# Attention products on values in zeroed columns, a merged middle stage and reordered rounds in a two-layer decoder

**Profile.** One profiled execution on the slowest core, in us unless ns is written; L12 is line 12 of the kernel. 1 busy time (PEld: TensorE's weight loads), 2 busy tenths in 40 slices (PEclk: granted clock), 3 DMA queues, 4 the chain that ended last, 5 costly groups with the idle time before them and its releaser, 6 DMA issues. The chain is left out here.

```text
span 1159.6 us, 20050 instructions
## 1 busy us (share of the span) xinstructions
PE 909.8 (78%) x7409; PEld 738.2 (64%) x7409; DVE 748.4 (65%) x2192; ACT 528.1 (46%) x1391; POOL 310.3 (27%) x393
## 2 busy tenths in 40 slices
PE   0798887887886535675996269899999999999997
PEld 0465555555555434675664157788888888888886
DVE  0578888888886577765112334666778787777643
ACT  0244444444443312331332134566667677767753
POOL 1323233233231000370000313333334344222210
PEclk9999999999998555697999555678989899999978
DMA  9100000000000072046111100021222222111123
GB/s 302 55 2 1 2 1 2 1 2 1 2 1 1 1 234 75 4 108 148 43 35 36 17 5 6 6 43 42 47 61 59 53 50 46 40 42 41 40 56 72
DMA packets 35461, 51.62 MB, mean 45 GB/s; under 512 B 5104, under 2 KB 25974, under 8 KB 33060
## 3 DMA queue, kind: packets, MB, share of 16 engines
q1 hardware_dynamic: 29624, 43.39, 14.8%
q0 software_dynamic: 2048, 2.78, 1.4%
q10 hardware_dynamic: 3692, 4.17, 1.2%
HBM read 42.76 MB, written 8.98 MB: 45 GB/s over the span
## 5 line engine op out<-in xcount | busy, mean ns | idle before, releaser
L435 POOL TENSOR_TENSOR work<-work,table 128x1 f32<-128x1 f32 x144 | 83.9, 586 | 295.3 <-DVE work L430 295.3
L521 POOL TENSOR_TENSOR work<-work 128x512 f32<-128x512 f32 x64 | 80.9, 1270 | 214.6 <-DVE work L790 214.6
L1779 PE MATMUL bank<-work,early 128*128 128x128 f32 x512 | 74.4, 293 | 20.6 <-ACT work L1920 20.2
L1779 PEld LDWEIGHTS bank<-work,early 128*128 128x128 f32 x512 | 68.1, 207 | 24.6 <-ACT work L1920 23.9
L554 PE MATMUL bank<-early,work 128*128 128x512 f32 x128 | 72.1, 656 | 11.1 <-DVE work L446 10.0
L1929 ACT ACTIVATE work<-bank,vec 128x128 f32<-128x128 f32 x256 | 72.0, 414 | 3.2 <-PE bank L1779 3.2
L1487 PE MATMUL bank<-work 128*128 128x34 f32 x512 | 71.3, 305 | 1.6 <-ACT work L481 1.6
L1802 PE MATMUL bank<-early,work 128*128 128x128 f32 x512 | 71.0, 286 | 1.4 <-DVE work L2073 1.4
L1487 PEld LDWEIGHTS bank<-work 128*128 128x128 f32 x512 | 69.8, 222 | 3.3 <-issue 2.3
L475 PE MATMUL bank<-table,work 128*128 128x128 f32 x384 | 55.8, 293 | 18.2 <-ACT work L1863 14.2
L1802 PEld LDWEIGHTS bank<-early,work 128*128 128x128 f32 x512 | 64.9, 200 | 3.0 <-DVE work L2073 1.6
(11 more groups left out here) (315 smaller groups left out, 2278.4 us busy)
## 6 DMA issues: line engine op xcount, KB each, us to landing
work<-cw_rows SPq DMA_DIRECT2D x32, 256.0 KB
small<-cw_rows SPq DMA_DIRECT2D x32, 256.0 KB, 4.8
work<-in_L_ffn_ew SPq DMA_DIRECT2D x2, 2048.0 KB, 11.5
x_slots<-work SPq DMA_DIRECT2D x1, 2560.0 KB, 10.3
work<-in_itok_BxS SPq DMA_DIRECT2D x10, 256.0 KB
early<-in_itok_BxS SPq DMA_DIRECT2D x10, 256.0 KB, 5.8
y_slots<-work SPq DMA_DIRECT2D x16, 128.0 KB, 1.8
early<-in_L_attn_W_qkv ACTq DMA_DIRECT2D x1, 1536.0 KB
```

The costliest lines, as they stand in the source:

```text
L435: pool.tensor_tensor(b.rstd, b.ve, k.minus_half, ALU.pow).then_inc(rstd_ready, 1)
L521: pool.tensor_tensor(q.ra[:, w], q.ra[:, w], q.rb[:, w], ALU.add).then_inc(s.roped, 1)
L1779: mm = pe.matmul(x.bank[1 + q % 2][:, m * P:(m + 1) * P], k.w1_exp1[:, w], x.x5T, start=True, stop=True)
```

**Starting point.**

| what | value |
|---|---|
| median of 3 runs | 1164.66 us (1155.33 to 1176.64) |
| the profiled execution's own time | 1161.38 us |
| its span | 1159.6 us |
| TensorE (PE) busy | 909.8 us, 78% |
| VectorE (DVE) busy | 748.4 us, 65% |
| ScalarE (ACT) busy | 528.1 us, 46% |
| GpSimd (POOL) busy | 310.3 us, 27% |

**Computes.**

```python
# layer 0
x = ln(x + attn0(x))          # 16 heads of 64, rotary, causal, two output matrices
x = ln(x + xattn0(x, ctx))    # one head of 128
x = ln(x + moe0(x))           # 16 experts of 256 hidden, top 2, capacity-limited, plus 2 shared experts:
#   match = topi == expert; wm = where(assigned, w_tok, -inf); vals, idx = top_k(wm, 320)
#   y = swiglu(flat[idx], w1, w3, w2) * vals;  out = zeros.at[idx].add(y) + mean of the shared experts
# layer 1
x = ln(x + block1(x))         # pre-norm block: 16 heads of 8, rotary, causal; gelu feed-forward of 512
x = ln(x + xattn1(x, ctx))    # 16 heads of 8, scores plus a bias from equal ids of query and key tokens:
#   s = Q K^T / sqrt(8) + B_struct;  out = softmax(s) V;  out @ Wo.T + bo
x = ln(x + moe1(x))           # 64 experts of 32 hidden, top 8, plus 2 shared experts; all computed densely
```

**Modification.** In the first rounds the score products of the two sequences go to different banks and to swapped halves of the output rows, two vector operations replace three at the residual, and the lists of all engines are in a new order with new lags. Dispatch, experts and start stage become one block, `middle`: the shared experts of the first six tiles are spread over the 18 search steps, one third of a tile to a step; the other ten follow during the scatter; the tokens come back in four pieces of four experts; the bias is built beside the experts, one part for each; the first gathers are issued in the same block, and the wait for layer 1's expert weights moves to their first use. In the second rounds the probabilities are normalised before they are transposed (a sum and a reciprocal on VectorE, the scaling on GpSimd), and 32 products of 64 keys, 32 columns and 64 queries replace the 8 products and the 2 folding products; each head's 8 value columns stand in a stride of 40, with zeros between, so that four heads add up in one 32-row group. The lists of the second rounds are in a new order too. The cut diff:

```diff
-    def q_scores(Q_, half):
-        if not half:
-            pe.wait_ge(s.qkT_done, 4 * Q_.n)
-        for m in range(4 * half, 4 * half + 4):
+    def q_scores(Q_):
+        pe.wait_ge(s.qkT_done, 4 * Q_.n)
+        for m in range(PAIRS):
             for seq in range(2):
                 for h in range(2):
                     rows, toks = slice(h * 64, h * 64 + 64), slice(m * P + seq * SEQ, m * P + seq * SEQ + SEQ)
-                    at = m % 4 * P + seq * SEQ
-                    mm = pe.matmul(q.bank[HALF_BANKS[half]][rows, at:at + SEQ], q.qkT[rows, toks],
+                    at = (h ^ seq) * 64
+                    mm = pe.matmul(q.bank[HALF_BANKS[seq]][at:at + 64, m * SEQ:(m + 1) * SEQ], q.qkT[rows, toks],
...
-                                   p.pT[keys, m * P + h * SEQ:m * P + (h + 1) * SEQ], start=True, stop=True)
+                                   p.pT[keys, m * P + (h ^ seq) * SEQ:m * P + (h ^ seq) * SEQ + SEQ],
+                                   start=True, stop=True)
...
-        link(normed(dve, p, P_, p.y, p.bank[1][:, 0:P], s.rstd_a))
-        link(dve.tensor_tensor(p.y, p.y, k.gamma[:, :], ALU.mult))
-        link(dve.tensor_tensor(p.y, p.y, P_.tile(k.x_all), ALU.add))
+        link(dve.scalar_tensor_tensor(p.y, p.bank[1][:, 0:P], p.mv[:, 0:1], k.gamma[:, :], ALU.subtract, ALU.mult))
+        dve.wait_ge(s.rstd_a, P_.n)
+        link(dve.scalar_tensor_tensor(p.y, p.y, p.rstd, P_.tile(k.x_all), ALU.mult, ALU.add))
...
+EARLY = 2 * RADIX_STEPS // 3
+PIECES = 3
+CHUNK = 4
...
-            for g in range(BIAS_GROUPS):
-                if g >= 2:
-                    sp.wait_ge(s.bias_done, g - 1)
-                load_ids(sp, k, s, keys, g)
-            sp.wait_ge(s.bias_done, BIAS_GROUPS - 1)
+            load_ids(sp, k, s, keys, 0)
             sp.wait_ge(k.scattered, 16 * 2 * TILES)
-            for j in range(ROWS0):
-                sp.dma_start(tokens[:, :, j, :], rows[:, j * P:(j + 1) * P, :].rearrange("e p d -> p e d"))\
-                  .then_inc(s.x_loaded, 16)
-            sp.dma_start(tokens[0:REST0, :, ROWS0, :], rows[:, ROWS0 * P:, :].rearrange("e p d -> p e d"))\
-              .then_inc(s.x_loaded, 16)
+            for n in range(E0 // CHUNK):
+                e = slice(n * CHUNK, (n + 1) * CHUNK)
+                for j in range(ROWS0):
+                    sp.dma_start(tokens[:, e, j, :], rows[e, j * P:(j + 1) * P, :].rearrange("e p d -> p e d"))\
+                      .then_inc(s.x_in[n], 16)
+                sp.dma_start(tokens[0:REST0, e, ROWS0, :], rows[e, ROWS0 * P:, :].rearrange("e p d -> p e d"))\
+                  .then_inc(s.x_in[n], 16)
+            sp.wait_ge(k.r_done, TILES)
+            load_ids(sp, k, s, keys, 1)
+            for e in range(E0):
+                sp.wait_ge(s.y_done, e + 1)
+                sp.dma_start(y_rows[e, 0:ROWS0 * P, :].rearrange("(j p) d -> p j d", p=P), tokens[:, e, 0:ROWS0, :])\
+                  .then_inc(k.y_stored, 16)
+                sp.dma_start(y_rows[e, ROWS0 * P:, :], tokens[0:REST0, e, ROWS0, :]).then_inc(k.y_stored, 16)
+                if e in (BIAS_PARTS, 2 * BIAS_PARTS):
+                    sp.wait_ge(s.bias_done, e // BIAS_PARTS)
+                    load_ids(sp, k, s, keys, e // BIAS_PARTS + 1)
             sp.wait_ge(s.bias_done, BIAS_GROUPS)
             for dst, src in early:
                 sp.dma_start(dst, src).then_inc(k.early_in, 16)
...
-            pool.wait_ge(k.scattered, 16 * 2 * TILES)
+            pool.wait_ge(k.y_stored, 16 * 2 * E0)
+            for tile in range(2):
+                gather_experts(pool, k, second_buffers(k)[0], tile)
...
+                    step = first + i
+                    tile, part = step // PIECES, step % PIECES
+                    if step < TILES:
+                        context_turned(step)
+                    if part < 2:
+                        shared_hidden(pe, k, s, shared[tile % LANES], tile, part)
+                    else:
+                        shared_turned(pe, k, s, tile + 1)
+                        if tile:
+                            shared_outputs(pe, k, s, shared[(tile - 1) % LANES], tile - 1)
+                    if step < TILES:
+                        context_keys_values(step)
...
+            for i in range(EARLY - 1, TILES):
+                if i + 1 < TILES:
+                    for part in range(2):
+                        shared_hidden(pe, k, s, shared[(i + 1) % LANES], i + 1, part)
+                if i + 2 < TILES:
+                    shared_turned(pe, k, s, i + 2)
+                shared_outputs(pe, k, s, shared[i % LANES], i)
...
+                if e % CHUNK == 0:
+                    pe.wait_ge(s.x_in[e // CHUNK], 16 * (ROWS0 + 1))
...
+                    tile, part = (first + i) // PIECES, (first + i) % PIECES
+                    if part == 0 and tile >= 2:
+                        shared_residual(dve, k, tile - 2)
+                    if part == 2:
+                        shared_gate(dve, k, s, shared[tile % LANES], tile)
...
+            shared_residual(dve, k, EARLY - 2)
+            for i in range(EARLY, TILES):
+                shared_gate(dve, k, s, shared[i % LANES], i)
+                shared_residual(dve, k, i - 1)
+            shared_residual(dve, k, TILES - 1)
...
+                dve.tensor_tensor(b.g[:, CAP:], b.s1[:, CAP:], b.bank[0][:, 0:CAP], ALU.mult).then_inc(s.g_e, 1)
+                structural_bias(dve, link, k, keys, e // BIAS_PARTS, e % BIAS_PARTS, s)
+            dve.wait_ge(k.y_stored, 16 * 2 * E0)
+            a, d, f, n, x = second_buffers(k)
+            for b in (d, n):
+                dve.memset(b.values, 0.0)
...
+def own_values(values):
+    return values.rearrange("p (n w) -> p n w", w=STRIDE)[:, :, 0:HD1]
 def narrow_outputs(pe, b, run, sems):
     pe.wait_ge(sems.values_done, run.n)
     pe.wait_ge(sems.pT_done, 2 * run.n)
-    for g in range(PAIRS):
-        w = slice(g * 2 * BLOCK, (g + 1) * 2 * BLOCK)
-        mm = pe.matmul(b.bank[0][:, w], b.pT[:, g * P:(g + 1) * P], b.blocks[:, w], start=True, stop=True)
+    for h in range(4):
+        for r in range(4):
+            for seq in range(2):
+                keys, at = slice(seq * SEQ, (seq + 1) * SEQ), 4 * STRIDE * r + 32 * h
+                mm = pe.matmul(b.bank[seq][32 * r:32 * r + 32, 0:SEQ], b.values[keys, at:at + 32],
+                               b.pT[keys, (4 * r + h) * SEQ:(4 * r + h + 1) * SEQ], start=(h == 0), stop=(h == 3))
     mm.then_inc(sems.o_ps, 1)
-def own_outputs(dve, link, b, run, sems):
-    dve.wait_ge(sems.o_ps, run.n)
-    out = b.bank[0][:, 0:PAIRS * 2 * BLOCK]
-    link(dve.reciprocal(b.rsum, out.rearrange("p (n w) -> p n w", w=BLOCK)[:, :, 2 * HD1]))
-    if run.u:
-        dve.wait_ge(sems.oT_ps, run.u)
-    for c in range(2):
-        rows = slice(c * SEQ, (c + 1) * SEQ)
-        own = b.own[rows, :].rearrange("p (b g n) -> p g b n", b=2, n=2 * HD1)[:, :, :, c * HD1:(c + 1) * HD1]
-        src = own_block(out, rows)[:, :, :, c * HD1:(c + 1) * HD1]
-        rs = b.rsum[rows, :].rearrange("p (g b) -> p g b", b=2).unsqueeze(3).to_broadcast([SEQ, PAIRS, 2, HD1])
-        ins = dve.tensor_tensor(own, src, rs, ALU.mult)
-    ins.then_inc(sems.own_done, 1)
-def folded_outputs(pe, k, b, run, sems):
-    pe.wait_ge(sems.own_done, run.n)
+def keep_outputs(act, b, run, sems):
+    act.wait_ge(sems.o_ps, run.n)
     for seq in range(2):
-        mm = pe.matmul(b.bank[1][:, seq * SEQ:(seq + 1) * SEQ], b.own[:, seq * P:(seq + 1) * P], k.fold[:, :],
-                       start=True, stop=True)
-    mm.then_inc(sems.oT_ps, 1)
-def keep_outputs(act, b, run, sems):
-    act.wait_ge(sems.oT_ps, run.n)
-    act.activation(b.oT, b.bank[1][:, 0:P], ACT.Copy).then_inc(sems.oT_done, 1)
+        ins = act.activation(b.oT[:, seq * SEQ:(seq + 1) * SEQ], b.bank[seq][:, 0:SEQ], ACT.Copy)
+    ins.then_inc(sems.oT_done, 1)
...
+        pool.tensor_copy(own_values(n.values), cut(C_.tile(k.ctx_all[:, :]), HD1)).then_inc(s.E.values_done, 1)
...
+    def c_scaled(C_):
+        pool.wait_ge(s.E.rsum_done, C_.n)
+        scaled(pool, n, n.s, s.E)
+    def s_scaled(S_):
+        pool.wait_ge(s.D.rsum_done, S_.n)
+        scaled(pool, d, d.s, s.D)
...
+    def s_sums(S_):
+        row_sum(dve, link, d, d.s, S_, s.D).then_inc(s.D.rsum_done, 1)
```

More of the change, by code:

```diff
@@ L148, in decoder_kernel @@
         k = Buffers()
-        (k.ident, k.causal, k.cos0, k.sin0, k.nsin0, k.cos1, k.sin1, k.nsin1, k.own_head,
-         k.head_mask, k.pair_mask, k.seq_mask, k.same_expert, k.earlier_chunk, k.slot0, k.iota, k.minus_half, k.cap, k.steps) = [table[:, a:b] for a, b in TABLE.values()]
-        k.A, k.tables, k.fold_table, k.table = A, tables, fold_table, table
+        (k.causal, k.cos0, k.sin0, k.nsin0, k.cos1, k.sin1, k.nsin1, k.own_head,
+         k.head_mask, k.pair_mask, k.same_expert, k.earlier_chunk, k.slot0, k.iota, k.minus_half, k.cap, k.steps) = [table[:, a:b] for a, b in TABLE.values()]
+        k.A, k.tables, k.identity, k.table = A, tables, identity, table
```

(213 more changed lines are left out.)

482 lines of the change are left out of this document (167 added, 315 removed).

**Outcome.** The kernel now needs 6.4% less time.

The changed kernel takes 1083.71 us (median of 4 runs, 1075.14 to 1089.84) against 1159.99 us of the kernel before (median of 4 runs, one more than in the table of the kernel before), a ratio of 0.9357 (95% interval 0.9249 to 0.9464). The forecast was 1086 us. Its profiled execution took 1080.36 us, with a span of 1078.6 us.

The account below looks back on a forecast made before the run. The prediction took TensorE to bound the second rounds (148.49 of 160 us busy) and summed 1165 - 40 - 14 - 25 - 3 + 5 = 1088 us; it predicted 1086 us, between 1045 and 1130.

Parts of the forecast that it names:

- the first rounds: First rounds: score products on all four quadrants and one vector operation less save about 1 us a round, 14 us.
- the middle: Between first and second rounds: 25 us from experts starting earlier, some 3 from gathers, less some 5 for the search.
- the second rounds: Second rounds, taken as bound by TensorE: about 50 us freed there, 40 us counted as saved because VectorE comes close.
- The term for the new products: Second rounds' attention: 64 instructions with 64 moving columns take 1.2 to 1.5 us, freeing about 1.6 us a run.
- the step that failed: First rounds: a tile's scores, twice 32 instructions at 1.15 us, fall to 1.16 us on all four quadrants.
- experts that no longer wait for the bias: Middle: the scatter begins near 482 us, so experts can start near 527 instead of 553 us, saving 25 us.
- the gathers: End of the middle: issuing the gathers in one block gives some 3 us.
- the search of the capacity thresholds: Middle: the search steps, now with shared experts on them, give back some 5 us.
- The strongest way to the other side: Second rounds: non-overlapping 32-column products take 3.4 us a run, VectorE and GpSimd passes lengthen rounds, lists stall; near 1180 us.

**Why the prediction was right in total, and wrong in its parts.**

The forecast was 1086 us, and 1083.71 us was measured. The total is right by luck, because two misses of about 18 us cancelled: the first rounds gained 32 us where 14 were forecast, and the middle gained 5 where 23 were. The largest part of the gain, 40 of 81 us between the two traces, lies in the second rounds, where new products and new lists together shorten a round and keep TensorE at its full clock.

**The second rounds: the size right, the mechanism half.** 40 us were forecast, and 40.2 us came over 15 rounds, with 3.7 us more in what follows. This is the main cause of the measured gain: putting the old products of probabilities with values back alone made the kernel 1120.69 us, 37 us slower, and the mean of its 15 rounds 27.28 us, as before the change, against 24.62 us. The term for the new products was too high: they take 0.89 us an attention run, not 1.2 to 1.5, against 3.06 us for products and folding before. But that freed time didn't become shorter rounds by itself, as the forecast had it. At full clock a round fell only from 25.77 to 25.12 us, since VectorE is now busy 23.26 us of it, 2.5 us more than before. The forecast had counted 1.2 us more (1.2 less 0.6 in each of two attention runs); one short operation a round that waits out GpSimd's scaling adds some 1.6 us. Most of the rest is TensorE's clock: of its last ten rounds the kernel before ran seven at a mean granted clock of 0.83 to 0.94 and 27.3 to 30.3 us and three at 1.00 and 25.8 us, the changed one all ten at 1.00. The forecast didn't name the clock, so that 40 us came out is partly luck. And in the steady rounds it needs both halves of the change: the new products in the old lists took 1118.28 us, the old products in the new lists 1120.69 us. The forecast gave the new order of the lists no term at all.

**The first rounds: the step that failed.** The forecast said that score products (queries with keys) on all four quadrants of the array would shorten a tile by their 1.15 us, with a vector operation less, about 1 us a round and 14 us in all. The scores did fall from 2.3 to 1.16 us a tile. With the old lists kept, they and the shorter residual brought a round from 21.84 to 21.20 us, and the search started 14.3 us earlier. That this equals the 14 forecast is chance: a round gave 0.64 us and not 1, 10.0 us by the last tile's scores, and 4.3 us came in the draining of the lists behind them. Which of the two, placement or residual, gave the 0.64 us wasn't tried. But the new order took it on to 19.02 us and gave 18.0 us more, and in that order the old placement of the scores costs nothing: 19.02 us a round, 1080.68 us in all against 1083.71. So TensorE's time doesn't bind such a round; VectorE, busy 18.1 of 19.0 us, is the engine left that can. What the order removed was mainly idle time of VectorE, 2.6 us a round with the old lists (18.61 busy of 21.20) and 0.9 us with the new ones. The failed step is that the forecast took a round's gain from TensorE's freed time, though VectorE was the fuller engine there before the change too (18.99 busy us of 21.84, TensorE 17.77), and gave the order no term.

**The middle: right at its start, wrong behind it.** The forecast was 25 us from experts that no longer wait for the bias, 3 from the gathers, less 5 for the search of the capacity thresholds. The experts did start 20.0 us sooner after the scatter's first transfer: 47.7 us where the forecast had 45. It had them start at 553 us before the change, and they started at 549.2; from 540 to 560 us TensorE was busy for 10.25 us, not nearly idle, because they begin there. The search grew by 0.7 us in the trace compared here, but with the same instructions it took from 67.7 to 79.9 us in other traces, so the forecast's 5 us are neither shown nor refuted. But the experts stage, which I had left as long as it was, grew from 86.7 to 97.3 us: three conversions of ids on ScalarE, 2.7 us each, stand before an expert's silu passes, and TensorE waits for them. With one of five conversions left the stage took 89.4 us; what makes the other 2.7 us isn't shown. And the start of the second rounds grew by 3.8 us instead of shrinking by 3: between the first gather and the first projection the DMA share is 0.73 now and 0.18 before, since layer 1's expert weights are now issued 1.7 us ahead of the first gather and before were issued 96 us ahead of it. The first gather lands 7.9 us after its issue and not 3.1, and GpSimd waits 8.11 us behind its gathers where it waited 4.33 (the changed kernel first, then the kernel before):

```profile
608.12 0.57 POOL L427 TENSOR_TENSOR work<-work,table 128x1 f32<-128x1 f32 x1 [8.11 <-DVE work L422]
645.21 0.57 POOL L435 TENSOR_TENSOR work<-work,table 128x1 f32<-128x1 f32 x1 [4.33 <-DVE work L430]
```

That this traffic delays the gathers was read from the traces only, not tried. Nor was the middle as a whole put back alone: its 5 us are read from one trace on either side.

**The strongest way to the other side** was that products of 32 columns don't overlap and take 53 ns an instruction. They take 28.5 us for 2048 instructions, 14 ns each and 0.89 us a run, not 3.4. The Trainium skill, TensorE: Matmul & The Clock Gate, Part 3, says that matmuls on separate tiles of the array run concurrently; the trace agrees.

**What to carry to other kernels.**

Where engines walk fixed lists, count the idle time between the steps of one round as a term of its own: an order that removes it can be worth more than a cheaper operation, and a cheaper operation may be worth nothing without it. Work moved "beside" a stage should be checked against the engine whose passes stand between two steps of the bottleneck, not against its busy share. Read the granted clock round by round before taking a round's length as the cost of its work.

**What the runs showed of the hardware.**

**In the steady second rounds TensorE's clock fell around the attention products with values, and not by TensorE's busy share.** In the kernel before, TensorE was idle 0.43 and 1.36 us, took up work again, ran the 34-column products for 3.73 us, and then fell to half clock (1.2 of 2.4 GHz) in some rounds:

```profile
963.01 1.10 PE L475 MATMUL bank<-table,work 128*128 128x128 f32 x8 [0.43 <-ACT work L1863]
965.47 1.16 PE L1779 MATMUL bank<-work,early 128*128 128x128 f32 x8 [1.36 <-ACT work L1920]
966.53 3.73 PE L1487 MATMUL bank<-work 128*128 128x34 f32 x32
970.19 0.67 PE L1792 MATMUL bank<-b_exp,work 64*128 64x128 f32 x2
970.79 2.08 PE L1795 MATMUL bank<-sw,work 128*128 128x128 f32 x8
```

With the old products in the new lists the clock fell in every steady round (mean 0.87) behind the same products, with no idle time over 0.5 us ahead; with the new products in the old lists it fell during or soon behind 3.6 us of idle time, ahead of the products. Rounds of the changed kernel, with gaps under 1 us and new products of 0.9 us, kept 1.00. The Trainium skill, TensorE: Matmul & The Clock Gate, section "HAM oscillation — how this bites in real kernels", tells of idle gaps that bring the throttle back; the kernel with 3.6 us of idle time agrees, while that with the old products in the new lists shows that a fall doesn't need a long gap. What decides was not settled.

**The same search takes 67.7 to 79.9 us.** Its instructions are the same in all kernels that spread shared experts over it; in five traces its length goes with the granted clock, which rises at another moment in each: 67.7 us at 0.83, 69.65 at 0.79, 74.2 at 0.71, 78.0 at 0.64, 79.9 at 0.59. This makes most of the spread between runs of the changed kernel plausible; before, the search ran at 0.50 throughout and took 68.93 us, without the shared experts.

**Many small products leave TensorE idle with nothing to wait for.** With the new products doubled, TensorE's timeline:

```profile
795.66 2.57 PE L1484 MATMUL bank<-work 64*32 64x64 f32 x232
800.06 0.43 PE L1484 MATMUL bank<-work 64*32 64x64 f32 x24 [1.83 <-issue]
```

In the changed kernel the gap is smaller: in two of ten steady rounds it lies in the products (0.82 us after 112 of 128 in one), in the other eight it is 0.77 us behind all 128. What fills it the trace doesn't show.

**A short VectorE operation waits out a long GpSimd one.** In the changed kernel, VectorE and then GpSimd:

```profile
872.42 1.92 DVE L432 TENSOR_SCALAR x_all<-work 128x128 f32<-128x128 f32 x1 [0.25 <-POOL work L427]
874.27 0.34 DVE L432 TENSOR_SCALAR work<-work 128x128 f32<-128x128 f32 x1
```

```profile
872.37 1.89 POOL L459 TENSOR_TENSOR work<-work 128x1024 f32<-128x1024 f32 x1
```

The same operation takes 1.92 us while GpSimd scales and 0.34 us behind it, some 1.6 us of VectorE in a steady round; in the kernel before, without the scaling, none of its 54 in the steady rounds took over 0.35 us. The Trainium skill, GPSIMD Engine Reference, section "Specifications", says that GpSimd shares its SBUF interfaces with VectorE and contends with VectorE's instructions that run in a two-port mode or read two SBUF inputs; the trace agrees in that one operation is held up, while a reduce of VectorE (L454) that overlaps the other scaling keeps its 1.21 us. In which mode each ran it doesn't show.
